# Loading the first y chunks and two quads of node rows for the LayerNorm between the layers inside the products' stage

## What was changed

The nine buffers of stored chunks (`zt`) and two of the three quad buffers (`x2s`), with their load semaphores, are taken ahead of the products' stage and stay through the LayerNorm stage, which uses the same `zt` buffers for y. The products' queue of loads gets two quads and the nine y chunks of the first round behind its last z load. The LayerNorm stage's queue leaves these out; it begins with the third quad. The products' stage holds two quad buffers more than before.

```diff
-        def phase(ctx):
+        def phase(ctx, early=()):
...
-            taken = []
+            taken = list(early)
...
+        XA = 2
+        shared = ExitStack()
+        sb, pb, sem = make(shared)
+        zt = {b: sb(f"zt_in{b}", [P, CN]) for b in stored}
+        x2s = [sb(f"x2s{h}", [R, QD, TC, D]) for h in range(XA)]
+        y_load = {b: nc.alloc_semaphore(f"y_loaded{b}") for b in stored}
+        x2_load = [nc.alloc_semaphore(f"x_loaded{h}") for h in range(QS)]
+
+        def load_quad_wide(eng, xs, n, h):
+
+            for lo, hi in split_rows():
+                eng.dma_start(xs[h][lo:hi, :, :, :].rearrange("p a j d -> p (a j d)"),
+                              x_wide[bass.ds(n * QS + h, 1), lo:hi, :].rearrange("i p c -> (i p) c"))\
+                    .then_inc(x2_load[h], 16)
+
+        def load_y(eng, n, b):
+
+            eng.dma_start(zt[b][:, :], zt_dram[bass.ds(n * S + b, 1), :, :].rearrange("a p n -> (a p) n"))\
+                .then_inc(y_load[b], 16)
...
                     run(sp, NC, (0, load))
+                    for h in range(XA):
+                        load_quad_wide(sp, x2s, 0, h)
+                    for c in range(NC - S, NC):
+                        b = c % S
+                        if b in stored:
+                            sp.wait_ge(z_lo_ready, c + 1)
+                            sp.wait_ge(y_store[b], 16)
+                            load_y(sp, 0, b)
...
-            sb, pb, sem = phase(ctx)
-            yt = {b: sb(f"yt{b}", [P, CN]) for b in stored}
-            xs = [sb(f"x2s{h}", [R, QD, TC, D]) for h in range(QS)]
+            sb, pb, sem = phase(ctx, list(y_load.values()) + x2_load)
+            yt, x_load = zt, x2_load
+            xs = x2s + [sb(f"x2s{h}", [R, QD, TC, D]) for h in range(XA, QS)]
...
-                    def load_wide(eng, n, b):
-                        if b % QD == 0:
-                            h = b // QD
-                            wait_reuse(eng, norm.u_ready, (n - 1) * S + b + QD)
-                            for lo, hi in split_rows():
-                                eng.dma_start(xs[h][lo:hi, :, :, :].rearrange("p a j d -> p (a j d)"),
-                                              x_wide[bass.ds(n * QS + h, 1), lo:hi, :]
-                                              .rearrange("i p c -> (i p) c")).then_inc(x_load[h], 16)
-
                     def load(n, b):
-                        if b in stored:
+                        first = isinstance(n, int) and n == 0
+                        if b in stored and not first:
                             wait_reuse(sp, r_ready, stored_before(n - 1, b) + 1)
-                            sp.dma_start(yt[b][:, :],
-                                         zt_dram[bass.ds(n * S + b, 1), :, :].rearrange("a p n -> (a p) n"))\
-                                .then_inc(y_load[b], 16)
-                        load_wide(sp, n, b)
+                            load_y(sp, n, b)
+                        if b % QD == 0 and not (first and b // QD < XA):
+                            wait_reuse(sp, norm.u_ready, (n - 1) * S + b + QD)
+                            load_quad_wide(sp, xs, n, b // QD)
```

More of the change, by code:

```diff
@@ L1049, in _ @@
                     act.activation(var1[:, :], var1[:, :], ACT.Sqrt).then_inc(s_sq, 1)
+        XA = 2
[13 more added lines that the diff above has]
+                .then_inc(y_load[b], 16)
         with ExitStack() as ctx:
             sb, pb, sem = phase(ctx)
-            zt = {b: sb(f"zt_in{b}", [P, CN]) for b in stored}
             z_hi = [sb(f"zt_rounded{b}", [P, CN], F32R) for b in range(4)]
@@ L1349, in gnn_kernel @@
         with ExitStack() as ctx:
-            sb, pb, sem = phase(ctx)
-            yt = {b: sb(f"yt{b}", [P, CN]) for b in stored}
-            xs = [sb(f"x2s{h}", [R, QD, TC, D]) for h in range(QS)]
+            sb, pb, sem = phase(ctx, list(y_load.values()) + x2_load)
+            yt, x_load = zt, x2_load
+            xs = x2s + [sb(f"x2s{h}", [R, QD, TC, D]) for h in range(XA, QS)]
             r = [sb(f"r{h}", [P, R, QD * TC]) for h in range(QS)]
             p_r = [pb(f"p_r{b}") for b in range(4)]
-            y_load = {b: sem(f"y_loaded{b}") for b in stored}
-            x_load = [sem(f"x_loaded{h}") for h in range(QS)]
             r_ready, k_ready = sem("bn_of_stored_ready"), sem("bn_of_kept_ready")
@@ L1436, in _ @@
                     norm.dve_run(dve, (0, total))
+        shared.close()
         keep.close()
```

## The program it belongs to

```python
z = (1.0 + eps) * h + aggr
z = jax.nn.relu(_batchnorm(z @ W1, g1, b1))     # W1: 128 x 256
z = z @ W2                                      # W2: 256 x 128
z = jax.nn.relu(_batchnorm(z, g2, b2))
L0 = z + h
...
x = _layernorm(x + L0, axis=-1)                 # so (2x + relu(bn(y))), y = z @ W2
```

## Baseline

| | before |
|---|---|
| median of 3 runs | 1439.54 us |
| profiled execution, its own time | 1436.37 us |
| its span in the trace | 1434.7 us |
| VectorE busy | 1179.5 us (82%) |
| TensorE matmul busy | 1168.2 us (81%) |
| ScalarE busy | 842.3 us (59%) |
| GpSimd busy | 785.6 us (55%) |
| DMA, mean over the span | 172 GB/s |

### One profiled run, no edit

How to read it: one execution, slowest core, us unless ns; L and a number is a source line. 1 busy time by engine, 2 the same in 40 slices (tenths; PEclk the granted TensorE clock), 3 DMA queues, 4 the chain that set the end, 5 groups by cost and what they waited for, 6 DMA issues and landing times. The chain is left out here.

```text
span 1434.7 us, 27017 instructions
## 1 busy us (share of the span) xinstructions
PE 1168.2 (81%) x7693; PEld 1029.2 (72%) x7693; DVE 1179.5 (82%) x2604; ACT 842.3 (59%) x1661; POOL 785.6 (55%) x643
## 2 busy tenths in 40 slices
PE   3699799999699999996444444189999999999982
PEld 1699799999577777774433333158888888888872
DVE  4568977766399999997777776449999999999996
ACT  0223232222388888885487777433677777777764
POOL 5888888883245555552333333288876666666100
PEclk9999999999899999998556555589999999999997
DMA  3989999995344444432999999383566666666444
GB/s 85 182 188 250 242 218 234 229 230 143 122 122 138 138 140 142 134 108 88 263 340 305 299 310 309 123 127 68 124 149 144 140 136 144 134 140 143 123 116 116
DMA packets 266568, 247.07 MB, mean 172 GB/s; under 512 B 38082, under 2 KB 254194, under 8 KB 260194
## 3 DMA queue, kind: packets, MB, share of 16 engines
q1 hardware_dynamic: 166835, 147.86, 43.2%
q0 software_dynamic: 36000, 51.67, 14.5%
q10 hardware_dynamic: 63609, 46.01, 10.7%
HBM read 155.43 MB, written 89.60 MB: 171 GB/s over the span
## 5 line engine op out<-in xcount | busy, mean ns | idle before, releaser
L1491 POOL DMA_INDIRECT x1g<-x_after_layer,src_all x200 | 278.9, 1394 | 141.5 <-PE p_xt L1549 72.1
L1323 ACT ACTIVATE norm_o<-norm_u,norm_nb,norm_var 125x128 f32<-125x128 f32 x752 | 302.7, 481 | 14.5 <-DVE norm_nb L1297 10.6
L224 POOL DMA_INDIRECT xg<-in_x_dram,src_all x200 | 259.2, 1296 | 71.5 <-issue 70.3
L1595 PEld LDWEIGHTS p_agg<-message_ring,hot 125*125 125x125 f32 x1600 | 185.6, 187 | 34.7 <-issue 32.0
L1419 PE MATMUL p_r<-ident,r 128*125 128x128 f32 x400 | 93.8, 426 | 139.0 <-POOL r L1393 125.5
L922 PE MATMUL p_agg<-message_ring,hot 125*125 x1600 | 193.3, 275 | 16.6 <-DVE hot L859 16.6
L1595 PE MATMUL p_agg<-message_ring,hot 125*125 x1600 | 190.7, 275 | 8.3 <-DVE norm_u L1732 7.8
L922 PEld LDWEIGHTS p_agg<-message_ring,hot 125*125 125x125 f32 x1600 | 184.6, 190 | 16.9 <-issue 16.9
L1419 PEld LDWEIGHTS p_r<-ident,r 128*125 128x125 f32 x400 | 87.3, 306 | 145.7 <-issue 95.2
L1249 DVE BATCH_NORM_STATS2 norm_st<-norm_u 125x6 f32<-125x128 f32 x800 | 173.2, 280 | 4.4
L1096 POOL TENSOR_TENSOR zt_rest<-zt_in,zt_rounded 128x500 fp32r<-128x500 f32 x75 | 121.2, 1617 | 86.3 <-ACT zt_rounded L1137 86.3
(11 more groups left out here) (207 smaller groups left out, 2426.8 us busy)
## 6 DMA issues: line engine op xcount, KB each, us to landing
xs<-in_x_dram SPq DMA_DIRECT2D x25, 896.0 KB
x2s<-in_x_dram SPq DMA_DIRECT2D x25, 896.0 KB
x_after_layer<-norm_o POOLq DMA_DIRECT2D x25, 896.0 KB, 9.9
x3s<-x_after_layer SPq DMA_DIRECT2D x25, 896.0 KB
out_dram<-norm_o ACTq DMA_DIRECT2D x25, 896.0 KB
z_transposed<-zt SPq DMA_DIRECT2D x75, 250.0 KB, 7.3
zt_in<-z_transposed SPq DMA_DIRECT2D x75, 250.0 KB, 2.8
z_transposed<-y ACTq DMA_DIRECT2D x75, 250.0 KB, 2.4
```

Source lines behind the costliest of these rows:

```text
L224: pool.indirect_dma_start(out=xg[k % ES][:, j, :], out_offset=None, in_=x, in_offset=bass.IndirectOffsetOnAxis(ap=src_all[:, k * TC + j:k ...
L1323: ins = act.activation(self.o[h][:, b % QD, j, :], self.u[b][:, j, :], ACT.Identity, bias=self.nb[h][:, g:g + 1], scale=self.var[h][:, g:g ...
L1491: pool.indirect_dma_start(out=xg[k % ES][:, j, :], out_offset=None, in_=x1_dram, in_offset=bass.IndirectOffsetOnAxis(ap=src_all[:, k * TC ...
L1595: mm = pe.matmul(p_agg[c % 2][0:R, j * D:(j + 1) * D], hot[c % HOTS][:, 2 * j + k, :], ring[:, k:k + RING, :][:, bass.ds(at[j], 1), :] .re ...
```

## Expected

The LayerNorm stage was taken as bound by transfers, the products' stage by VectorE and TensorE. 14 us of moved transfers less 6 to 7 us of DMA idling gave about 7.5 us gained: 1432 us, range 1426 to 1437.

## Timing with the edit

Run time went down by 0.91%.

The kernel with the change took 1429.05 us (median of 17 runs, 1421.6 to 1435.88), the kernel before, run beside it, 1442.79 us. The ratio is 0.9909 with a 95% interval of 0.9888 to 0.9929: 13.1 us less, 10.2 to 16.2. Each ratio here compares fast runs alone and need not be the quotient of the two medians; the microseconds gained or lost are worked out from it. The profiled execution after took 1426.91 us, with a span of 1425.3 us.

The account below looks back on a forecast made before the run.

Parts of the forecast that it names:

- The stage is bound by transfers, the products' stage is not: LayerNorm stage: DMA share 1.03 at 276 to 318 GB/s; products' last 40 us: VectorE and TensorE full, DMA share 0.19.
- The first reload is issued about 7.3 to 7.5 us earlier: LayerNorm stage's start: the next round's first load, issued at 694.33 us before, is let go at about 687.
- the four sums, at 1.6 us each: LayerNorm stage's start: the first quad's sums, about 1.6 us each, which the next round's first load needs.
- The moved loads cost 14 us, 4.35 MB at 310 GB/s: Two quads and nine y chunks leave the LayerNorm stage for the idle products' stage: 14 us of transfers.
- About 6 to 7 us are given back, since the DMA engines idle until the first four sums are done: Before the first reload only the third quad (1 MB, 3.3 us) moves, so DMA idles about 6 us.
- The gain is also how much earlier the reload is issued: LayerNorm stage: about 7.5 us gained equals the reload's earlier issue; all that follows shifts by it.
- The other side, a burst that holds up the products' loop: Products' loop: early loads delay z loads and y stores, about 1446 us if all 14 paid; slower: chance 0.05.

## Looking back

### Why the prediction was right in direction and short by 6 us

The forecast was 1432 us (1426 to 1437), about 7.5 us faster; the change measured 1429.05 us, and 13.1 us (10.2 to 16.2) faster than the kernel before beside it. That the time lies inside the range is in part luck: the kernel before measured 1439.54 us ahead of the forecast and 1442.79 us beside the change.

The main cause of the outcome: the LayerNorm stage is bound by its transfers, and 4.35 MB of loads left it for the end of the products' stage, whose DMA engines were idle. From the fold of the moments to the last store the stage went from 242.0 to 228.5 us, in one profile each. Moving the nine y chunks alone brought 11.7 us (7.2 to 16.1), moving the two quads alone 8.1 us (3.3 to 12.8). Loading 7.17 MB of unused data into that stage in its later rounds cost the changed kernel about 23 us as quads and 30 us as y chunks, so transfer time is what it pays for; sharing the buffers with no load moved changed nothing that the times show (ratio 1.0001, 0.9974 to 1.0028).

- *The stage is bound by transfers, the products' stage is not.* Right. The DMA share stayed at 1.03 after. The moved loads raised the share in the last 40 us of the products from 0.19 to 0.65, and with all of them in place the products ended within 0.7 us of where they had (672.8 and 673.1 us, in the two kernels with added loads, against 672.4).
- *The first reload is issued about 7.3 to 7.5 us earlier.* Right: 14.4 us after the fold instead of 21.9, 7.5 us earlier. The forecast put it at about 687 us, on the positions of the profile before. The terms that it lists add up to 687.6, which is 6.7 us earlier than 694.33; of them the four sums, at 1.6 us each, were too long, as they took 5.2 us together.
- *The moved loads cost 14 us, 4.35 MB at 310 GB/s.* By the traces this term was mis-sized. The 310 GB/s were read off a stretch in which loads and stores share the engines; there the stores run at 384 GB/s of their own packets' time and the loads at 266. The first round alone, with no stores, ran at 262 GB/s. By that rate, the moved loads held the engines for an estimated 16.6 us (4.35 MB at 262 GB/s). The times of the kernels with added loads do not tell 262 from 310 GB/s.
- *About 6 to 7 us are given back, since the DMA engines idle until the first four sums are done.* The idle time is there, but it is nearly 5 us: a share of 0.09 from 687 to 692 us, which is 4.6 us in that stretch alone. With only the y chunks or only the quads moved there was none at that place (0.98 and 1.03). 16.6 less 4.6 is 12.0 us, inside the measured interval; 14 less 4.6 would be 9.4 us, outside it.
- *The gain is also how much earlier the reload is issued.* This was the wrong step; the agreement of 14 - 6.5 with 7.5 was a coincidence that looked like a check. Before, the reload was put behind loads of the first round that were still under way: its first y chunk was used 11.9 us after the reload's issue (694.33 and 706.20). After, it met an empty queue: 7.6 us (issued at 691.73, in use at 699.35). The data of the second round were there 11.8 us earlier, not 7.5. Moving only the y chunks showed the same (issue 5.1 us earlier, data 8.9, time 11.7, 7.2 to 16.1), and moving only the quads (3.9, 8.1, and 8.1, 3.3 to 12.8).
- *The other side, a burst that holds up the products' loop.* It did not happen.

The Trainium skill bears on the price: the section "Bandwidth" of "DMA: Bandwidth & Descriptors" describes a fixed overhead for each packet, which weighs more the shorter the packet is. The traces agree in direction, and by little: the packets of a y chunk hold 2,000 bytes and those of a quad 8,192, and in the LayerNorm stage before they ran at 266 and 271 GB/s of their own time. With 7.17 MB added as y chunks the stage moved 284 GB/s, against 303 as quads, but there the quads' own packets slowed too, to 237 GB/s, so packet length alone does not explain that; the reason stays open.

What stays open: a single profile of this stage varies by about 4 us at about equal time (242.0 us before, 237.9 us with the buffers shared and no load moved), and that of the products' stage by 5 to 7 us (last section). So the 1 us between 12.0 and the timed 13.1 is not assigned, and the price of a moved byte and the idle time rest on traces of the stage's start and not on the times.

### What to carry to other kernels

As a first estimate, price a transfer that is to be moved by its own queue in its own stretch (bytes over its share of the engines' time), not by the GB/s of a window in which faster stores run beside it. When a load is issued earlier, look at what still stands ahead of it in the queue: the gain is when its data land. And before more is moved early, look for the dependency that lets the DMA engines idle next, here the four sums before the first reload.

### What the runs showed of the hardware that was not expected

The products' stage has two rhythms. In the profile after, between about 395 and 455 us, VectorE's cast of 128 x 1000 took 1.73 to 1.74 us in every second chunk instead of 0.67 us, and VectorE's subtract behind such a cast 1.18 instead of 1.67 us. VectorE and GpSimd there:

```profile
419.46 1.74 DVE L1205 CAST hid_rounded<-hid 128x1000 fp32r<-128x1000 f32 x1
421.12 0.68 DVE L1214 BATCH_NORM_STATS2 stats<-p_y 128x6 f32<-128x500 f32 x1
421.72 1.18 DVE L1209 TENSOR_TENSOR hid_rest<-hid,hid_rounded 128x1000 fp32r<-128x1000 f32 x1
422.82 0.67 DVE L1205 CAST hid_rounded<-hid 128x1000 fp32r<-128x1000 f32 x1
423.41 0.68 DVE L1214 BATCH_NORM_STATS2 stats<-p_y 128x6 f32<-128x500 f32 x1
424.00 1.67 DVE L1209 TENSOR_TENSOR hid_rest<-hid,hid_rounded 128x1000 fp32r<-128x1000 f32 x1
```

```profile
419.27 1.39 POOL L1123 TENSOR_TENSOR zt_rest<-zt_in,zt_rounded 128x500 fp32r<-128x500 f32 x1 [0.78 <-ACT zt_rounded L1164]
423.17 1.44 POOL L1123 TENSOR_TENSOR zt_rest<-zt_in,zt_rounded 128x500 fp32r<-128x500 f32 x1 [2.51 <-ACT zt_rounded L1164]
```

The other rhythm, in the profile before:

```profile
423.62 0.67 DVE L1178 CAST hid_rounded<-hid 128x1000 fp32r<-128x1000 f32 x1
```

```profile
423.69 1.73 POOL L1096 TENSOR_TENSOR zt_rest<-zt_in,zt_rounded 128x500 fp32r<-128x500 f32 x1 [1.05 <-ACT zt_rounded L1137]
```

Overlap alone does not make the cast long. It is long where GpSimd's subtract is already running when the cast starts (419.27 and 419.46). Where GpSimd starts during the cast (423.69 and 423.62), the cast keeps its 0.67 us and VectorE's next subtract takes 1.67 us. The long cast ends 0.54 us after GpSimd's subtract (421.20 and 420.66), as if it had waited for it. In all seven profiles each of the 34 long casts started while GpSimd's subtract ran, and none of the short ones did.

Two casts start 6.13 us apart for two chunks (419.46 to 425.59), 3.07 us a chunk; in the other rhythm a chunk takes 2.77 us. Before about 455 us the profiles after, with the shared buffers alone and with the quads alone ran in the slower rhythm, and their folds came at 677.4, 679.1 and 677.1 us; those of before and of the two kernels with added loads did not, and theirs came at 672.4 to 673.1 us. With the y chunks alone the stage ran in the faster rhythm too; its first cast came 3.4 us later than before, and its fold at 675.9 us. In these single profiles the rhythm follows neither the early loads nor the buffers' places. The Trainium skill, in "Key points" of the "GPSIMD Engine Reference", says that GpSimd shares its SBUF interfaces with VectorE and contends there with VectorE instructions in a 2-port perf mode or with two SBUF inputs; these rows agree, with 1.67 against 1.18 us for the subtract, which has two inputs, and 1.74 against 0.67 us for the cast, whose mode no row shows. What brings one rhythm or the other was not tried, and how often each occurs in the timed runs is not known.
